# Five bands instead of three in a sparse two-layer graph kernel, with narrow bands shared by two row tiles, and the diagonal loaded by DMA

**Profiler page.** How to read it: one execution, slowest core, us unless ns; L and a number is a source line. 1 busy time by engine, 2 the same in 40 slices (tenths; PEclk the granted TensorE clock), 3 DMA queues, 4 the chain that set the end, 5 groups by cost and what they waited for, 6 DMA issues and landing times.

```text
span 1327.7 us, 20914 instructions
## 1 busy us (share of the span) xinstructions
PE 1056.3 (80%) x4983; PEld 691.7 (52%) x4983; DVE 959.2 (72%) x5160; ACT 877.8 (66%) x1210; POOL 737.0 (56%) x907
## 2 busy tenths in 40 slices
PE   3778898878888888788778888778778786966785
PEld 1445555555555555455445555445555454645664
DVE  2476766867767767887777777788778877747776
ACT  6677777877777767676776777676677665301555
POOL 1345435344444476665545445666766765477775
PEclk9688767887767777878887678797888988657555
DMA  9999999999999999999999999999999995011232
GB/s 383 405 406 382 387 399 383 386 410 400 408 375 405 409 355 394 374 383 395 401 407 357 389 395 402 362 402 392 355 397 381 388 385 159 21 25 37 81 90 78
DMA packets 111409, 442.89 MB, mean 334 GB/s; under 512 B 24546, under 2 KB 65242, under 8 KB 71284
## 3 DMA queue, kind: packets, MB, share of 16 engines
q1 hardware_dynamic: 66004, 410.46, 77.7%
q0 software_dynamic: 22752, 20.79, 5.4%
q10 hardware_dynamic: 22528, 10.25, 2.8%
HBM read 441.62 MB, written 10.24 MB: 340 GB/s over the span
## 4 chain that ended last, share of the span: by engine, by line
DMA 39%; PE 30%; DVE 12%; issue 10%; ACT 4%; POOL 2%; SPq 1%; ACTq 0%; POOLq 0%; DVEq 0%
DMA arena<-in_adj_dram 37%; PE bank L581 14%; ACT signs L786 3%; PE bank L609 2%; PE bank L600 2%; DMA Gy<-y_scratch,jall 2%; POOL Gy L485 2%; PE bank L633 2%; PE bank L653 2%; PE bank L634 1%; PE bank L627 1%; PE bank L703 1%; PE bank L635 1%; DVE agg L1045 1%; SPq L391 1%
## 5 line engine op out<-in xcount | busy, mean ns | idle before, releaser
L786 ACT ACTIVATE signs<-arena 128x2500 bf16<-128x2500 f32 (+1 forms) x316 | 721.7, 2284 | 159.8 <-DMA arena<-in_adj_dram 154.0
L581 PE MATMUL bank<-signs,pow 128*128 128x500 bf16 (+1 forms) x1580 | 510.3, 466 | 203.4 <-ACT signs L786 202.2
L581 PEld LDWEIGHTS bank<-signs,pow 128*128 128x128 bf16 (+1 forms) x1580 | 157.0, 113 | 424.5 <-ACT signs L786 243.8
L519 POOL DMA_INDIRECT G<-in_L_gnn_item_feat_dram,jall x237 | 237.6, 1002 | 72.3 <-issue 68.6
L485 POOL DMA_INDIRECT Gy<-y_scratch,jall x237 | 236.8, 999 | 72.2 <-issue 68.2
L515 POOL DMA_INDIRECT vraw<-in_adj_dram,vix x237 | 227.6, 960 | 74.1 <-issue 70.8
L509 POOL TENSOR_TENSOR vix<-rel,tile_base 128x3 uint32<-128x3 uint32 x79 | 14.7, 187 | 354.2 <-DVE vall L1030 303.1
L962 DVE COPY fields<-bank 128x19 f32<-128x19 f32 x79 | 14.0, 177 | 131.2 <-PE bank L594 131.1
L600 PEld LDWEIGHTS bank<-fields,steps_m 128*128 128x128 f32 x474 | 97.0, 275 | 22.2 <-issue 11.5
L1045 DVE SCALAR_TENSOR_TENSOR agg<-own,diag,bank 128x129 f32<-128x129 f32 x79 | 27.5, 348 | 102.8 <-PE bank L609 102.8
L842 ACT ACTIVATE sq<-agg 128x2 f32<-128x2 f32 x79 | 15.9, 202 | 127.0 <-DVE agg L1054 126.6
(11 more groups left out here) (153 smaller groups left out, 1975.2 us busy)
## 6 DMA issues: line engine op xcount, KB each, us to landing
arena<-in_adj_dram SPq DMA_DIRECT2D x312, 1250.0 KB, 18.7
own<-in_L_gnn_item_feat_dram ACTq DMA_DIRECT2D x78, 64.0 KB, 8.0
y_scratch<-arena ACTq DMA_DIRECT2D x78, 64.0 KB
out_dram<-arena SPq DMA_DIRECT2D x19, 256.0 KB
arena<-in_x_dram SPq DMA_DIRECT2D x9, 512.0 KB, 21.7
vraw<-in_adj_dram,vix POOLq DMA_INDIRECT x237
G<-in_L_gnn_item_feat_dram,jall POOLq DMA_INDIRECT x237, 6.1
Gy<-y_scratch,jall POOLq DMA_INDIRECT x237, 5.7
```

What stands on the lines that cost most here:

```text
L519: pool.indirect_dma_start(G[r][:, q, 0:D], None, item, bass.IndirectOffsetOnAxis(ap=jall[:, t * CH + q:t * CH + q + 1], axis=0), bounds_ch ...
L581: last = nc.tensor.matmul(psM[t % 2][:, 0:CW], pow2[0:n, blk, :], src[0:n, j * CW:(j + 1) * CW], start=(blk == 0), stop=(blk == NB - 1))
L786: nc.scalar.activation(signs[k % SIGN_RING][0:n, :], piece[k % ADJ_RING][0:n, :], ACT.Sign, accum_out=sgn_all[0:n, t, p:p + 1]).then_inc(s ...
```

**Old kernel.**

| | us |
|---|---|
| median of 3 runs | 1327.88 (1327.19 to 1328.35) |
| profiled execution, its own time | 1329.53 |
| its span in the profile | 1327.7 |

**Reference program.**

```python
def _L0_gnn_ref(user_feat, item_feat, adj, W_item, b_item, W_user, b_user):
    h = item_feat @ W_item.T + b_item
    b = user_feat @ W_user.T + b_user
    return jax.nn.relu(adj @ h + b)

def _L1_gnn_ref(H, A_tilde, W):
    d_inv_sqrt = jnp.sum(A_tilde, axis=1) ** (-0.5)
    A_norm = d_inv_sqrt[:, None] * A_tilde * d_inv_sqrt[None, :]
    H_next = A_norm @ H @ W
    return jax.nn.relu(H_next)

x = _layernorm(x + _L0_gnn_ref(x, L0_gnn_item_feat, adj, ...), axis=-1)
x = _layernorm(x + _L1_gnn_ref(x, adj, L1_gnn_W), axis=-1)
```

**Patch.**

- Five bands instead of three. The first covers the columns of tiles 0 to 28 and stays one list of up to 128 entries a tile. The four others (tiles 29 to 41, 42 to 54, 55 to 66, 67 to 78) have lists of up to 64 entries, kept in one half of the partitions, so that two neighbouring tiles share one list and one gather. A tile still has three lists for layer 0: the narrow bands go in pairs into two of them.
- `merge` copies the halves into shared lists, in groups of eight tiles (two at the end). A shared chunk is multiplied once for each of its two tiles, over 64 partitions each. In one iteration the products of one tile are summed in PSUM and added once (`sum_chunks`, `add_sums`).
- Chunks can be gathered one iteration earlier behind their band (7 instead of 8); y is scaled on ACT instead of DVE and stored in the same iteration. The pipeline has 8 stages instead of 10.
- The scatter tables of the chunks left for the end get a buffer each in the freed stream buffers, and `build_ahead` makes them partly during the drain. At the end the chunk's product comes ahead of that with the identity. The check of the fault flag is moved from the drain into the end part.
- The diagonal comes by DMA out of the adjacency in memory, ten groups of eight tiles (each element its own run of 4 bytes) and the last tile; the DVE reads, and the wait for them before a buffer is loaded again, go.

```diff
-    BT = (NT // 3, 2 * (NT // 3), NT)
-    THR = (BT[1] * P, BT[0] * P, 0)
-    LAST_TILE = (NT - 1, BT[1] - 1, BT[0] - 1)
-    STAGES = 10
+    ENDS = (29, 42, 55, 67, NT)
+    NBD = len(ENDS)
+    WIDE = NBD - 1
+    LAST_TILE = tuple(e - 1 for e in reversed(ENDS))
+    THR = tuple(e * P for e in reversed(ENDS[:-1])) + (0,)
+    NP = (NT + 1) // 2
+    STAGES = 8
+    def half(b, t):
+        if b == WIDE:
+            return slice(0, P)
+        return slice(0, HALFP) if b % 2 == t % 2 else slice(HALFP, P)
...
+    units = [(WIDE, t) for t in range(NT)] + [(b, k) for b in range(WIDE) for k in range(NP)]
     for i in range(ITERS - 2):
...
+        ready = [u for u in units if u not in order and LAST_TILE[u[0]] <= i - 7
+                 and merges[merge_of[tiles_of(u)[-1]]][1] - 1 <= i - 7]
...
                     if k >= ADJ_RING:
                         j = k - ADJ_RING
                         sp.wait_ge(s_sign[j % PIECES], j // PIECES + 1)
-                        if j % PIECES in [o[0] for o in own_columns(j // PIECES)]:
-                            sp.wait_ge(s_diag, j // PIECES + 1)
...
+            diag_view = adj_flat[0:(NFULL * P - 1) * (N + 1) + 1:N + 1, :].rearrange("(t p) o -> p (t o)", p=P)
...
             def load_group(g):
                 t0, t1 = g * XT, min((g + 1) * XT, NFULL)
+                sp.dma_start(diag[:, t0:t1], diag_view[:, t0:t1],
+                             allow_slow_non_contiguous=True).then_inc(s_diag[g % 2], 16)
                 sp.dma_start(xall[:, t0:t1, :],
                              x[t0 * P:t1 * P, :].rearrange("(b p) d -> p b d", p=P)).then_inc(s_x[g % 2], 16)
...
-            for c in range(NEARLY, NT * CH):
+            for c in range(NEARLY, len(order)):
                 gather_y(c)
...
+            def product(into, c, t, tables, first, last):
+                if c < NEARLY:
+                    pe.wait_ge(s_M2, c + 1)
+                else:
+                    pe.wait_ge(s_M2late, c - NEARLY + 1)
+                pe.wait_ge(s_G2[c % GRING], 16 * (c // GRING + 1))
+                h = half(order[c][0], t)
+                return nc.tensor.matmul(into, tables[h, :], G2[c % GRING][h, :], start=first, stop=last)
...
             for t in range(NT):
...
-                nc.tensor.matmul(psL2[t % len(psL2)], ident[:, :], zacc[:, t, :], start=True, stop=False)
-                for c in (chunk_of[c] for c in rest_of[t]):
-                    pe.wait_ge(s_M2, c + 1)
-                    pe.wait_ge(s_G2[c % GRING], 16 * (c // GRING + 1))
-                    nc.tensor.matmul(psL2[t % len(psL2)], M2[c % MRING][:, :], G2[c % GRING][:, :],
-                                     start=False, stop=(c == last_chunk[t])).then_inc(s_L2, 1)
+                for c in ahead_of:
+                    product(into, c, t, M2late[c - NEARLY], c == ahead_of[0], False)
+                ins = nc.tensor.matmul(into, ident[:, :], zacc[:, t, :], start=False, stop=not after)
+                if after:
+                    ins.then_inc(s_half, 1)
+                    nhalf += 1
+                    pe.wait_ge(s_half, nhalf)
+                for c in after:
+                    ins = product(into, c, t, M2late[c - NEARLY], False, c == after[-1])
+                ins.then_inc(s_rest, 1)
...
-                if live(i - 7):
-                    store_y(i - 7)
...
+                if live(i - 6):
+                    scale_y(i - 6)
+                    store_y(i - 6)
...
+            def merge(g):
+                lo, hi = merges[g]
...
+                for e in range(min(2, hi - lo)):
+                    n = (hi - lo - e + 1) // 2
+                    k = slice(lo // 2, lo // 2 + n)
+                    for b in range(2):
+                        h = half(b, e)
+                        for pair, lists in ((jpair, jall), (rpair, rall), (vpair, vall)):
+                            of = lists[h, :].rearrange("p (t q) -> p q t", q=CH)[:, 0:2, lo + e:hi:2]
+                            last = nc.vector.tensor_copy(pair[h, b:WIDE:2, k], of)
+                last.then_inc(s_mrg, 1)
```

More of the change, by code:

```diff
@@ L1 @@
+import collections
+import itertools
 from contextlib import ExitStack
@@ L19 @@
 CH = 3
+HALFP = P // 2
+MERGE = 8
 RING = 3
@@ L23 @@
 EARLY = 4
-LATE = 4
+LSLOTS = 4
+AHEAD = 6
 GRING = 8
@@ L28 @@
 OB = 4
+FLAG_AT = 8
 EXP_MASK = 0x7F800000
@@ new lines, in gnn_kernel, with tiles_of @@
+    NS = NBD + 1
+    NF = 1 + NBD + SLOTS
+    STAGES = 8
+    ITERS = NT + STAGES
+    def half(b, t):
+        if b == WIDE:
+            return slice(0, P)
+        return slice(0, HALFP) if b % 2 == t % 2 else slice(HALFP, P)
+    merges, lo = [], 0
+    while lo < NT:
+        n = MERGE if lo + MERGE < NT - 4 else 2
+        merges.append((lo, min(lo + n, NT)))
+        lo += n
+    merge_of = [g for g, (lo, hi) in enumerate(merges) for t in range(lo, hi)]
+    def tiles_of(unit):
+        b, n = unit
+        return [n] if b == WIDE else [t for t in (2 * n, 2 * n + 1) if t < NT]
@@ new lines, in place, with number, apart @@
+    def place(b, t):
+        return 1 if b == WIDE else 0 if half(b, t).start == 0 else 2
+    def number(tiles, units):
+        use = {u: max(t for t in tiles if t in tiles_of(u)) for u in units}
+        return sorted(units, key=lambda u: (use[u], place(u[0], use[u]), u[0]))
+    def apart(tiles, units):
+        latest = {}
+        for t in tiles:
+            for b in sorted((u[0] for u in units if t in tiles_of(u)), key=lambda b: place(b, t)):
+                if b == WIDE:
+                    latest = {}
+                elif latest.setdefault(t % 2, place(b, t)) != place(b, t):
+                    return False
+        return True
@@ L84, in gnn_kernel @@
[L84 to L95, removed]
+        for u in ready:
+            tiles_now = sorted({t for v in now + [u] for t in tiles_of(v)})
+            if len(now) < EARLY and apart(tiles_now, now + [u]):
+                now.append(u)
@@ new lines, in gnn_kernel @@
+        tiles_now = sorted({t for u in now for t in tiles_of(u)})
+        now = number(tiles_now, now)
+        early.append([len(order) + n for n in range(len(now))])
+        order += now
+        early_sums.append([(t, in_turn(t, early[i])) for t in tiles_now])
+    early += [[], []]
+    early_sums += [[], []]
+    NEARLY = len(order)
+    sums_until = list(itertools.accumulate(len(x) for x in early_sums))
+    chunks_until = list(itertools.accumulate(len(x) for x in early))
+    NSUMS = sums_until[-1]
@@ new lines, in gnn_kernel, with slots @@
+    first_sum, last_sum = {}, {}
+    for n, t in enumerate(t for now in early_sums for t, _ in now):
+        first_sum.setdefault(t, n)
+    bare = [t for t in range(NT) if t not in first_sum]
+    order += number(range(NT), [u for u in units if u not in order])
+    assert len(order) == len(units)
+    rest_of = [in_turn(t, range(NEARLY, len(order))) for t in range(NT)]
+    def slots(i):
+        count = [0, 0]
+        out = []
+        for t, _ in early_sums[i]:
+            out.append((t % 2, count[t % 2]))
+            count[t % 2] += 1
+        assert max(count) <= LSLOTS
+        return out
@@ L97, in gnn_kernel, with last_use, early_last_use @@
+    def last_use(c):
+        return tiles_of(order[c])[-1]
+    def early_last_use(i, c):
+        return [t for t, chunks in early_sums[i] if c in chunks][-1]
     x1_dram = nc.dram_tensor("x1_scratch", (N, D), F32, kind="Internal").ap()
@@ L148, in gnn_kernel @@
         entry_no = sb("entry_no", [P, CH])
-        band_floor = sb("band_floor", [P, CH])
+        band_floor = [sb(f"band_floor{b}", [P, CH]) for b in range(2)]
+        thr_tab = sb("thr_tab", [P, NBD])
+        cap_tab = sb("cap_tab", [P, NBD])
         halves = sb("halves", [P, SLOTS])
@@ L180, in gnn_kernel @@
         vall = sb("vall", [P, NT * CH])
-        valid = sb("valid", [P, NT * CH])
+        valid = [sb(f"valid{b}", [P, CH]) for b in range(RING)]
+        jpair = sb("jpair", [P, WIDE, NP], U32)
+        rpair = sb("rpair", [P, WIDE, NP])
+        vpair = sb("vpair", [P, WIDE, NP])
         vraw = [sb(f"vraw{b}", [P, CH]) for b in range(RING)]
@@ L225, in gnn_kernel @@
         s_x = [sem(f"x_landed{g}") for g in range(2)]
-        s_diag = sem("diagonal_read")
+        s_diag = [sem(f"diagonal_landed{g}") for g in range(2)]
         s_adj = [sem(f"adj_landed{s}") for s in range(ADJ_RING)]
@@ L354, in stored @@
             return 16 * (t // RING + 1)
[L356 to L360, removed]
         batches = [list(range(b, min(b + OB, NFULL))) for b in range(0, NFULL, OB)] + [[NT - 1]]
         NSTORED = 16 * len(batches)
-        NZERO = 12 + 3 * RING + GRING
+        NZERO = 15 + 3 * RING + GRING
         NCONST = 5
@@ L678, in _ @@
                     fold(i, 3)
-                for n, c in enumerate(chunk_of[c] for c in early[i - 1]):
-                    sum_chunk(c, n)
+                if i >= 1:
+                    sum_chunks(i - 1)
                 if live(i - 1):
@@ L686, in _ @@
```

(96 more changed lines are left out.)

200 lines of the change are left out of this document (93 added, 107 removed).

**After the run.** Slower: a run takes 3.7% more time than it did.

| | before | changed |
|---|---|---|
| time, median | 1327.80 us (1327.19 to 1328.35, 4 runs) | 1377.30 us (1371.42 to 1381.21, 4 runs) |
| ratio, 95% interval | | 1.037 (1.033 to 1.041) |

The account below looks back on a forecast made before the run. It took adjacency rows to bound the kernel until about 1110 us, then POOL's gathers to pace the last part. Terms -24 - 10 - 5 + 20 = -19 us gave 1309 us, range 1272 to 1348.

Parts of the forecast that it names:

- the end part 24 us shorter: End part after the stream: 79 tiles at 1.0 us, 79 us instead of 103, minus 24 us.
- the drain 10 shorter: Drain, iterations of 14.5 us: y is stored at the end of one iteration instead of in the next, minus 10 us.
- 5 from less work there: Scatter tables for the end built ahead, and one sum instead of several added per tile and iteration: minus 5 us.
- 20 us lost to the diagonal loads: Stream: ten diagonal loads by DMA at 1 to 4 us a group, 10 to 40 us in all, 20 likeliest.
- 1.0 us a tile, because PE no longer waits: End part: PE, ACT and DVE become the limit, PE without waits between products; 79 us instead of 103.
- 45 gathers left for the end: End part: narrow bands leave about 45 gathers, 59 us, so POOL no longer sets the pace.
- its slower case: Diagonal groups cost 4 us each, PE's clock stays low, end part at 1.24 us a tile gives back 5 us: 1353 us.
- the dip in throughput: Stream, where a group of x lands: 406 to 317 GB/s for 14 us, 3.1 us lost a group.
- bound by the adjacency rows until about 1110 us: Stream: 400 MB of adjacency rows set the pace; work moved between DVE, ACT and PE is worth nothing there.
- the promised 15 us: Minus 10 us from storing y in the same iteration, minus 5 us from tables built ahead and fewer sums.

**Why the prediction was wrong.**

It forecast 1309 us, 19 us less, from four terms: the end part 24 us shorter, the drain 10 shorter, 5 from less work there, and 20 us lost to the diagonal loads. Measured were 1377.3 us against 1327.8, ratio 1.037 (1.033 to 1.041). The profiled executions differ by 26 us in the end part, 10 in the drain and 14 in the stream, all of them losses.

**The main cause.** More than half of the slowdown comes from the shape of the new products in the end part. A shared chunk is multiplied over 64 of the 128 rows for each of its two tiles, between products with the identity over 128 rows. In the profiled execution PE ran from about 1150 us to the end at a granted clock of 0.50, the lower level of 1.2 GHz. In the end part it did so though it was busy 96 to 100% of the time, and it became the bottleneck: 1.44 us for a tile with one shared chunk, 1.65 us with two, against the 1.31 us at which the old kernel gathered. With the same products over all 128 rows in the end part alone the clock rose to 1.00 and the kernel took 1342.7 us instead of 1377.3 (one run); the end part shrank from 136.1 to 108.4 us, below the 109.9 us of the kernel before. With the early products over 128 rows too it took 1344.7 us in four runs, the end part 108.0 us. So all growth of the end part was the shape of its products; the other 15 us or so, by which these two kernels are still slower than the kernel before, lie in the drain and the stream. In the other direction, making only the end part's chunk products of the old kernel 64 rows high, with as many products and gathers, gave 0.50 throughout and 1339.8 us instead of 1329.6, ratio 1.008 (1.006 to 1.010).

**Two prices in one shape.** With both products of the old kernel's end part over 64 rows the clock was still 0.50, yet the kernel took 1329.5 us, ratio 1.001 (1.000 to 1.002). A product then followed the last after 0.43 us, against 0.72 us where 64 and 128 rows alternate at the same clock. The low clock came with the half rows, in every kernel whose end part had them; PE became the bottleneck by the low clock and the alternation together. Why half rows leave the clock low is open. The Trainium skill, "TensorEngine Tiling (Array Packing)", Key Properties, says that switching the tiling mode drains the engine. These two spacings agree with that, and differ by 0.3 us for float32 products at 1.2 GHz.

**The failed step: 1.0 us a tile, because PE no longer waits.** The prediction took the end part as 79 tiles of 1.0 us, 24 us less than the 103 us of the gathers before. It counted 45 gathers left for the end, and priced PE as if a tile had the same two products as before without the waits between them; its slower case, in which the clock stays low, shows that it counted on a higher one. Each of these was wrong. The program's lists leave 71 chunks for the end, since at most four go out early in an iteration and eight iterations in between have none ready, and each shared chunk is two products, so that 137 stood where 79 had been. And the gaps did close, with no effect on the clock. The count alone would have spoiled the term: with 128 rows and the clock at 1.00 for most of it, the end part still took 108.4 us, 1.37 us a tile and 1.5 us less than before instead of 24. The Trainium skill, "TensorE: Matmul & The Clock Gate", Part 1, says that the default state is the throttled one and that activity releases it; this trace differs from the plain reading of that, as a PE without gaps stayed at 0.50 for over 100 us while its products with data had 64 rows, and the measurement decides. The prediction named a low clock as its strongest way to the other side, but at 1.24 us a tile, a figure from products of one shape; it was 1.72 on average (136.1 / 79).

**The diagonal by DMA: 20 us forecast, 5 measured, within the scatter.** The term was taken from the dip in throughput where 1024 runs of 512 bytes of x land, though the diagonal's runs carry 4 bytes each. With the diagonal read by DVE again the kernel took 1372.1 us, 5 us less, and the interval of its ratio (1.031 to 1.036) overlaps with that of the changed kernel. Up to 700 us the kernel before and the changed one both move 393 GB/s. The mechanism was not there at that size.

**The drain: 10 and 5 us shorter forecast, 10 longer measured.** Storing y one iteration earlier and building tables ahead brought little, and the drain got more products: the four chunks of each of its iterations, two of them shared, are six products where there were at most four. With shared chunks summed early for the even tile alone, 168 early products instead of 258, the drain took 72.3 us instead of 81 to 86, and the kernel 1364.0 us. So against the 76.1 us before some 4 of the promised 15 us were there, and the extra products took them back. Giving these early products 128 rows brought nothing: 1344.7 us, no less than with 128 rows in the end part alone.

**The stream.** The forecast had it bound by the adjacency rows until about 1110 us, so that PE's work in it would cost nothing. That held up to 700 us. From there to 1100 us ACT had waited 58.1 us for adjacency pieces before the change, and no such wait shows in the changed kernel: the transfer no longer set the pace. PE was busy 341 us in 400 instead of 323, and the rate fell from 383 to 371 GB/s. Nothing shows that the extra early products did this: with 168 of them instead of 258 PE was as busy (342.6 us), the rate was 379 GB/s and the stream ended at 1150.3 us, and among kernels with the very same stream the rate lay between 371 and 382 GB/s and the end between 1147 and 1155 us, against 1141.7 before. Some 6 to 14 us of the later stream stay without a proven cause.

**What to carry to other kernels.**

Sharing a gather between two tiles halves the gathers, not the products; count the products on PE before calling PE free, and read at which clock its rows were taken. A product over half the partitions is no cheaper for PE than a full one unless a product over the other half stands right beside it, and between full-height products it can cost more. Padding with zero rows in the scatter table, so that the product runs over all 128 partitions, is then the shape to try first. It was not built here; the kernel that has its shape took 1342.7 us, less than the 1377.3 of the changed kernel and still more than the 1327.8 before. A PE that is busy all the time is no sign of a high clock; read the granted clock beside the busy time.

**What the hardware showed that was not expected.**

- PE at 96 to 100% busy kept a granted clock of 0.50 for over 100 us while the products with data had 64 rows; one bfloat16 product of 512 columns and 128 rows more a tile did not raise it (0.50, 1453.9 us). The same products over 128 rows ran at 1.00 for most of the end part.
- At a clock of 0.50 a float32 product of 128 columns starts 0.43 us after the last where both have 64 rows, and 0.72 us after it where one has 64 and the other 128.
- Two such products over different halves of the partitions, side by side, overlap: the second starts 0.10 us after the first, and the pair takes 0.07 us longer than one (0.79 and 0.72 us to the start of the next product, which has 128 rows).
- Ten loads of about 1024 single 4-byte elements, in the middle of a stream that keeps all DMA engines busy, cost 5 us together by the medians (1377.3 and 1372.1 us), with intervals that overlap.
